# A two-layer graph kernel whose two hardware loops are written out as straight code

**Profiler page.** The page is one execution under the profiler, slowest core; times in us unless marked ns, Lnnn a source line. Parts: engine busy times, 40 slices in busy tenths (PEclk is TensorE's granted clock), DMA queues, the critical chain, the costliest instruction groups (busy, mean ns, idle before and its releaser), DMA issues.

```text
span 2536.9 us, 53572 instructions
## 1 busy us (share of the span) xinstructions
PE 2372.5 (94%) x13864; PEld 1975.4 (78%) x13864; DVE 2289.2 (90%) x5593; ACT 1888.8 (74%) x4364; POOL 1572.4 (62%) x1614
## 2 busy tenths in 40 slices
PE   1699999999998999999999999989999999999998
PEld 1477877877876788888878788768888888888886
DVE  6799989988987889989989999979999999999997
ACT  0488988988987889889889889856656565666565
POOL 0456656656654566566566566547777777777775
PEclk8899999999999999999999999999999999999999
DMA  6487655655778756556556556545555555555442
GB/s 123 104 250 214 195 171 183 194 175 179 190 162 152 173 175 197 173 175 198 174 173 198 175 181 197 189 141 153 153 153 150 151 151 150 147 147 144 138 127 61
DMA packets 229850, 420.65 MB, mean 166 GB/s; under 512 B 48642, under 2 KB 153346, under 8 KB 229448
## 3 DMA queue, kind: packets, MB, share of 16 engines
q1 hardware_dynamic: 177656, 323.30, 43.6%
q0 software_dynamic: 51200, 94.10, 13.0%
q10 hardware_dynamic: 864, 2.01, 0.6%
HBM read 248.54 MB, written 181.85 MB: 170 GB/s over the span
## 4 chain that ended last, share of the span: by engine, by line
PE 72%; issue 11%; POOL 7%; DVE 5%; DMA 2%; ACT 2%; SPq 0%; ACTq 0%; DVEq 0%; POOLq 0%
PE psum L1168 16%; PE psum L1154 15%; PE psum L1294 14%; PE psum L1327 7%; PE psum L1180 5%; PE psum L1137 4%; PE psum L1318 3%; POOL slot_ix L521 3%; PE psum L1191 2%; POOL work L521 2%; PE psum L1308 2%; PE psum L1281 2%; PE psum L1283 2%; POOL work L575 1%; DMA xg<-in_x 1%
## 5 line engine op out<-in xcount | busy, mean ns | idle before, releaser
L1168 PE MATMUL psum<-root_hi,ht_lo 128*128 128x256 f32 x1568 | 494.4, 315 | 57.4 <-ACT psum L653 57.2
L565 POOL TENSOR_TENSOR work<-work 128x512 f32<-128x512 f32 x200 | 207.5, 1037 | 481.3 <-DVE work L1005 481.3
L1005 DVE SCALAR_TENSOR_TENSOR work<-work,psum 128x1024 f32<-128x1024 f32 x400 | 485.7, 1214 | 11.6 <-issue 11.0
L1168 PE MATMUL psum<-root_hi,ht_hi 128*128 128x256 f32 x1568 | 441.1, 281 | 0.0
L1168 PE MATMUL psum<-root_lo,ht_hi 128*128 128x256 f32 x1568 | 440.9, 281 | 0.0
L673 ACT ACTIVATE zg<-zg,nb_d,rs_d 128x256 f32<-128x256 f32 (+1 forms) x784 | 425.9, 592 | 1.1 <-DVE nb_d L872 1.0
L1168 PEld LDWEIGHTS psum<-root_hi,ht_lo 128*128 128x128 f32 x1568 | 297.9, 190 | 134.7 <-ACT psum L653 63.2
L1294 PE MATMUL psum<-root_sb,work 128*128 128x256 f32 x1600 | 380.5, 381 | 3.8 <-ACT work L766 3.8
L841 DVE TENSOR_TENSOR zg<-psum,xg 128x512 f32<-128x512 f32 x392 | 267.5, 682 | 80.3 <-issue 52.5
L1154 PE MATMUL psum<-xt_hi,root_lo 128*128 128x512 f32 (+1 forms) x784 | 316.7, 404 | 18.2 <-DVE xt_lo L832 14.7
L1294 PEld LDWEIGHTS psum<-root_sb,work 128*128 128x128 f32 x1600 | 289.7, 191 | 35.3 <-ACT work L766 4.0
(11 more groups left out here) (115 smaller groups left out, 5551.7 us busy)
## 6 DMA issues: line engine op xcount, KB each, us to landing
xg<-in_x SPq DMA_DIRECT2D x195, 512.0 KB, 4.2
out_y<-zg SPq DMA_DIRECT2D x195, 512.0 KB
src_rows<-work SPq DMA_DIRECT2D x200, 128.0 KB
agg<-work SPq DMA_DIRECT2D x200, 128.0 KB
work<-src_rows SPq DMA_DIRECT2D x200, 128.0 KB, 2.1
work<-agg SPq DMA_DIRECT2D x200, 128.0 KB, 2.1
trow<-typ_slots SPq DMA_DIRECT2D x16, 600.0 KB, 5.8
work<-in_x,src_sb POOLq DMA_INDIRECT x200
```

What stands on the lines that cost most here:

```text
L565: nc.gpsimd.tensor_tensor(four[:, :, 0:2], four[:, :, 0:2], four[:, :, 2:4], ALU.add).then_inc(ea.half, 1)
L1005: nc.vector.scalar_tensor_tensor(out_ap, four, scalar, w_ap, op, ALU.mult).then_inc(e.prod, 1)
L1168: last = nc.tensor.matmul(psum[0:m, ZB, a * D:(a + 1) * D], part[:, b, j, t * m:(t + 1) * m], root[:, j, :], start=False, stop=(a == 1 and ...
```

**Timings so far.**

| what | value |
|---|---|
| median of 3 runs | 2528.82 us (2526.06 to 2531.33) |
| the profiled execution's own time, and its span | 2539.07 us, 2536.9 us |
| instructions in the span | 53572 |
| PE, DVE, ACT, POOL busy | 2372.5 (94%), 2289.2 (90%), 1888.8 (74%), 1572.4 (62%) us |
| granted TensorE clock, mean | 0.977 |
| chain that ended last, by engine | PE 72%, issue 11%, POOL 7%, DVE 5%, DMA 2%, ACT 2% |
| instruction queues | q14: 109 packets, 0.89 MB; q8: 21 packets, 0.34 MB |
| stage one, first and last residual add (L841) | 98.3 to 1682.6 us |

**Computes.**

```python
def rgcn_layer(x, src, dst, edge_type, W, root, bias):
    xj = x[src]
    out = x @ root + bias
    for r in range(16):                       # a scan in the reference
        mask = (edge_type == r).astype(x.dtype)
        s = segment_sum(xj * mask[:, None], dst, num_segments=N)
        cnt = segment_sum(mask, dst, num_segments=N)
        h = s / maximum(cnt, 1.0)[:, None]
        out = out + einsum('nbi,bio->nbo', h.reshape(N, 64, 4), W[r]).reshape(N, 256)
    return out

h = relu(rgcn_layer(x, src, dst, edge_type, W1, root1, bias1))
h = rgcn_layer(h, src, dst, edge_type, W2, root2, bias2)
return layernorm(x + h)                       # over the 256 numbers, eps 1e-5
```

**Modification.** Index objects carry either a constant or a loop register plus a constant. The two `Fori` loops go, and the same bodies are emitted for every group and chunk with constants. So semaphore targets, tile columns and memory addresses that were computed from a register are constants. The order of operations on every engine stays. The wait for the pieces of the one-hot table, which only chunks 0 to 15 had, is emitted where a chunk needs a further piece.

```diff
-A_PRO = 16
-A_UN = 12
-A_IT = (SINGLE - A_PRO) // A_UN
-A_END = A_PRO + A_UN * A_IT
-P_PRO = 16
-P_IT = (NCH - P_PRO) // 8
...
             def chunk_weights(n):
-                if n.i is None and n.at < A_PRO:
-                    pe.wait_ge(onehot_ready, (n.at + 1) * P // TROW + 1)
+                if n.at > 0 and pieces_of(n.at) > pieces_of(n.at - 1):
+                    pe.wait_ge(onehot_ready, pieces_of(n.at))
                 slot_weights(ea, 0, n)
...
-def past_chunks(n):
+def pieces_of(n):
 
-    return n.i is None and n.at >= NCH
+    return -(-(n + 1) * P // TROW)
...
     def run(eng):
-        for k in range(A_PRO):
-            chunks(Idx(k), Idx(k))
-        with eng.Fori(0, A_IT) as i:
-            for v in range(A_UN):
-                chunks(Idx(A_PRO + v, i), Idx(A_PRO + v, i))
-        for k in range(A_END, SINGLE):
+        for k in range(SINGLE):
             chunks(Idx(k), Idx(k))
         for k in range(PAIRED):
             chunks(Idx(SINGLE + k), Idx(SINGLE + 2 * k), 2)
...
-    for n in range(P_PRO):
+    for n in range(NCH):
         for k, stage in stages:
             if n >= k:
                 stage(Idx(n - k))
-    with eng.Fori(0, P_IT) as i:
-        for u in range(8):
-            for k, stage in stages:
-                stage(Idx(P_PRO + u - k, i, 8))
     for n in range(NCH, NCH + lag):
```

More of the change, by code:

```diff
@@ L61 @@
 SUM_BANKS = (1, 4, 5, 6)
-assert P_PRO + 8 * P_IT == NCH and A_END + 7 < NG and A_END <= SINGLE and SINGLE + PAIRED + ALONE == NG + 1
-assert TROW * TYPE_PIECES == SLOTS and TYPE_PIECES <= A_PRO
+assert SINGLE + PAIRED + ALONE == NG + 1
+assert TROW * TYPE_PIECES == SLOTS
 A_LEAD = 3
@@ L71, with __init__ @@
 class Idx:
-    def __init__(self, at, i=None, by=A_UN):
+    def __init__(self, at, i=None, by=8):
         self.at, self.i, self.by = at, i, by
```

**Effect.** Run time went down by 2.9%.

The changed kernel takes 2455.32 us (median of 4 runs, 2450.8 to 2460.56) against 2528.91 us of the kernel before, measured beside it; the ratio is 0.971, with a 95% interval of 0.9685 to 0.9735. That is 73.6 us less. The profiled executions took 2458.44 and 2539.07 us, each a little above its median.

A forecast was written before the change was run, and what follows sets the result against it. The prediction took TensorE to bound both stages. From 2529 us it took 73 us for stage one's returns and 9 us for stage two's, giving 2447, then gave back 15: 2462 us, range 2438 to 2510.

The forecast's parts named there:

- the first term: Stage one's loop: 5.2 us over the steady pace at each return, 14 passes, 73 us taken off.
- The split of the 5.2 us: Stage one's loop return: about 3 us idle front end, VectorE above all; the rest TensorE restarting, some matmuls at lower clock.
- The second stage: Loop of 8 chunks: a chunk across the return takes 4.50 instead of 4.12 us; 0.38 us, 23 times, 9 us off.
- The 15 us given back: Straight code on the engines: waits for code may stay or multiply among data transfers, so 15 us less gain.
- The sum without that deduction: Whole kernel: 2529 - 73 - 9 = 2447 us, before giving back 15 us.
- The way to the other side: Both stages: code delivery falls behind transfers, all four engines halt; adds 180 us, about 2627 us; chance of slower 0.10.

**Why the prediction was right, and where it was not.**

**The main cause.** VectorE's looped program in stage one had 378 instructions, which it had to fetch again at each return of the loop, 4.8 packets of 8 KB each time. It stood still for 3.0 to 8.6 us at each of 13 returns, 49 us in all, until 1.6 to 1.8 us after a packet of code had arrived. TensorE, which waits for VectorE through ScalarE's bias copy, stood still with it for 44 us, and behind 11 of the 13 returns its granted clock fell to the lower level of 1.2 GHz for a few microseconds. Putting the loop back on VectorE alone gave 2540.2 us where the kernel before took 2535.2, with stage two still written out. Leaving loops on TensorE, ScalarE and SyncE in stage one, with VectorE written out, gave 0.9688 of the time before, no worse than the change's 0.971.

**What bounds the kernel, and the first term.** The prediction had TensorE set the pace, 7.52 us a group inside a pass of the loop of 12 groups, with 5.2 us more at each return, and took off 73 us. Right: the pace stayed 7.52 us and stage one became 70.5 us shorter. But it counted 14 returns; 14 passes have 13, so each was worth 5.4 us, and two small errors cancel in part.

**The split of the 5.2 us.** It said about 3 us of idle front end, on VectorE above all, and the rest a slow restart of TensorE. Right: in the return at 515 us VectorE waited 3.12 us, and TensorE restarted at a granted clock of 0.60 over its first 4 us. "Above all" was too weak; VectorE was the only one whose return counted in stage one.

**The second stage.** It took off 9 us for 23 returns of the loop of 8 chunks (they are 22) at 0.38 us. The traces show 10.4 us, and the kernel with stage one alone written out stands 8.5 us above the changed one. Right in size.

**The 15 us given back.** This step failed. The prediction added 15 us for waits for code in straight code. It held that ten of VectorE's 24 issue waits, up to 8.6 us long, were no returns and might stay or multiply in straight code. In the trace of the kernel before, 13 of the 24 are the 13 returns, the one of 8.6 us among them (it ended at 819 us; between 700 and 900 us the DMA engines were busy for 0.76 of their time, and its packet of code started 6.5 us after VectorE had stopped), and the other eleven are of 0.25 to 0.34 us. In straight code VectorE waits 0.8 us in "issue" in the whole looped stretch. Straight code cost nothing that the trace shows, though the instruction queues moved 1.88 MB more.

**Why the time still landed near.** The sum without that deduction was 2447 us, the forecast 2462, the measurement 2455.3. By the traces the span fell by 80.6 us, against 82 in the sum; by the medians the time fell by 73.6. The profiled execution of before stood 10.2 us above its median and that of after 3.1 above, which is the difference of 7 us. The prediction took terms read in an execution of 2539 us off a median of 2529; why that execution was longer than the others is not shown. So the 15 us stood for something that did not happen, and that 2462 lies about as near to the measurement as 2447 would have is chance.

**The way to the other side.** Code falling behind the data transfers on all engines, 180 us, did not happen: the code of four engines came in 145 packets spread over 2456 us, and VectorE hardly waited for it. What costs is the fetch after a jump back: at each of the 13 returns the packet started only 1.0 us or more after VectorE had stopped. The Trainium skill, page "Runtime: NRT & Kernel Launch", section "Instruction fetch mechanics", says the same: prefetch is sequential, and a taken branch to code that is no longer held waits for a DMA fetch. The traces agree, with 3.0 to 8.6 us on VectorE at the returns where code was fetched again and 0.5 us where none was (the loop of 8 chunks in stage two). The same section gives two pages of 256 instructions as what most engines hold. Here 512 instructions were not what a loop could count on, and the measurement decides: a body of 378 was fetched again in two places of VectorE's program, 130 instructions apart, and on ScalarE a body of 294 in stage two was fetched again, while one of 281 in stage one was not, in two places. Whether length or the number of packets that a body touches separates the last two is not shown.

**What to carry to other kernels.**

When a loop's pass is longer than its steady pace times its steps, look at each engine's first instruction after the return: an "issue" wait of 3 us or more, together with instruction packets beyond what the program's length gives, meant here that the body is fetched again. Shorten the body of that engine (in stage two one of 145 instructions cost VectorE 0.5 us a return; in stage one it was not tried) or write out its part alone. Here writing out one engine in one stage was worth nearly the whole gain of that stage, and making a body longer to save returns did the opposite (24 chunks a pass instead of 8: 2484.8 against 2466.4 us). And price the return by what the busiest engine loses, its idle time plus its matmuls at the lower clock, not by the idle time alone.

**What the runs showed of the hardware that was not expected.**

- Whether a return is cheap went with the length of each engine's body, and TensorE kept a longer one than the others. VectorE: 145 instructions cost 0.5 us a return, 378 and 419 cost 3.8 to 4.1 us of waiting on average. ScalarE: 281 not fetched again, 294 fetched again with waits of 2.3 to 3.1 us (at one place in the program). TensorE: 681 not fetched again.
- The code of the four engines other than TensorE comes in packets of 128 instructions, one at a time. At all 13 returns of the kernel before, VectorE goes on 1.6 to 1.8 us after the one packet that arrives while it is idle, and the length of its wait, 3.0 to 8.6 us, follows the start of that packet, 1.0 to 6.5 us after VectorE had stopped.
- A return fetches more than the body: 4.8 to 5 packets, some 620 instructions, for VectorE's 378. Whether the surplus is code past the loop's end was not tried.
- VectorE alone in stage one's loop was slower than all four in it (2540.2 us; ratio 1.0017, interval 1.0004 to 1.0031), although stage two was straight there and saved some 9 us. Its issue waits grew from 52.5 to 58.1 us, which is only a part. Why the returns cost 6.0 us each instead of 5.4 is left open.
